# A two-layer block on eight cores: wider second gate product, filter outputs turned by DMA

**Profiler page.** The page is one execution under the profiler, slowest core; times in us unless marked ns, Lnnn a source line. Parts: engine busy times, 40 slices in busy tenths (PEclk is TensorE's granted clock), DMA queues, the critical chain, the costliest instruction groups (busy, mean ns, idle before and its releaser), DMA issues.

```text
span 3989.4 us, 62737 instructions; the slowest of 8 cores (3965.2 to 3989.4 us)
## 1 busy us (share of the span) xinstructions
PE 3528.3 (88%) x20791; PEld 1771.4 (44%) x20791; DVE 1816.5 (46%) x3829; ACT 1656.5 (42%) x3060; POOL 369.6 (9%) x568
## 2 busy tenths in 40 slices
PE   1066788999999999999999999999999999999789
PEld 0024334554455444554455444544455444544334
DVE  5425416661275406661275406651275406651343
ACT  2455336551365316551365316551364316541222
POOL 0010002000010002000010002000010002000100
PEclk6588799999999999999999999999999999999899
DMA  8999796955431463235431463235431463135213
GB/s 242 250 229 141 236 247 126 160 125 179 158 101 54 131 207 114 72 87 178 159 101 52 129 211 119 67 91 178 155 106 48 135 209 119 62 98 178 74 64 106
DMA packets 256718, 548.52 MB, mean 137 GB/s; under 512 B 172313, under 2 KB 172475, under 8 KB 224922
## 3 DMA queue, kind: packets, MB, share of 16 engines
q0 software_dynamic: 66176, 363.70, 32.1%
q1 hardware_dynamic: 189082, 164.04, 14.3%
q10 hardware_dynamic: 1152, 16.78, 1.4%
HBM read 514.38 MB, written 59.51 MB: 144 GB/s over the span
## 4 chain that ended last, share of the span: by engine, by line
PE 65%; DVE 11%; DMA 7%; DVEq 6%; issue 5%; ACT 4%; ACTq 2%; SPq 0%; another core or an unknown queue 0%; POOL 0%; POOLq 0%
PE psD L1326 21%; PE psD L1539 13%; PE psD L820 7%; PE psD L1702 5%; PE psD L841 3%; PE psX L1718 3%; PE psY L1718 3%; DVE z L1587 2%; DMA dqb<-w_d 2%; DMA s_wg<-qo 1%; PE psX L1299 1%; PE psY L245 1%; PE psX L245 1%; DVEq L1229 1%; PE psD L1452 1%
## 5 line engine op out<-in xcount | busy, mean ns | idle before, releaser
L1539 PE MATMUL psD<-ringq,yqf 128*128 128x512 fp8e4 x4096 | 997.7, 381 | 32.6 <-ACT tslc L1565 20.5
L1539 PEld LDWEIGHTS psD<-ringq,yqf 128*128 128x128 bf16 x4096 | 383.1, 98 | 393.6 <-issue 66.8
L1326 PE MATMUL psD<-ff,ring 128*128 128x512 bf16 x2048 | 462.9, 379 | 0.0
L820 PE MATMUL psD<-h,ring 128*128 128x512 bf16 x1536 | 370.3, 387 | 15.7 <-DMA ring<-w_v 6.6
L1336 ACT ACTIVATE hid<-psD,b1b 128x512 bf16<-128x512 f32 x128 | 87.9, 687 | 701.5 <-PE psD L1326 701.4
L1326 PEld LDWEIGHTS psD<-ff,ring 128*128 128x128 bf16 x2048 | 200.5, 98 | 241.7 <-issue 0.3
L1587 DVE SCALAR_TENSOR_TENSOR z<-psD,ystat,tslc 128x512 bf16<-128x512 f32 x256 | 191.9, 749 | 160.1 <-PE psD L1539 110.2
L1565 ACT ACTIVATE tslc<-psD,ystat 128x512 bf16<-128x512 f32 x256 | 175.6, 686 | 195.7 <-PE psD L1539 171.1
L1326 PE MATMUL psD<-h,ring 128*128 128x512 bf16 x1024 | 244.5, 382 | 1.0 <-DVE do_feat L263 1.0
L1326 PE MATMUL psD<-do_feat,ring 128*128 128x512 bf16 x1024 | 241.9, 379 | 0.0
L820 PEld LDWEIGHTS psD<-h,ring 128*128 128x128 bf16 x1536 | 149.8, 99 | 203.9 <-issue 36.0
(11 more groups left out here) (317 smaller groups left out, 5343.4 us busy)
## 6 DMA issues: line engine op xcount, KB each, us to landing
ring<-s_wf POOLq DMA_DIRECT2D x124, 1024.0 KB, 7.1
x<-x SPq DMA_DIRECT2D x16, 2048.0 KB, 11.7
ringq<-s_wg POOLq DMA_DIRECT2D x64, 512.0 KB, 3.6
ringq<-s_wu POOLq DMA_DIRECT2D x64, 512.0 KB, 3.5
ringq<-s_wd POOLq DMA_DIRECT2D x64, 512.0 KB, 3.9
ring<-s_cv POOLq DMA_DIRECT2D x48, 512.0 KB, 4.0
wsl<-w_g SPq DMA_DIRECT2D x8, 2048.0 KB, 33.2
s_wf<-w_f POOLq DMA_DIRECT2D x16, 1024.0 KB, 20.6
```

Source lines behind the costliest of these rows:

```text
L820: i = e.matmul(ps[b][:, :], sl[:, k * 512 + (m % 4) * 128:k * 512 + (m % 4) * 128 + 128], h[:, k * 512:(k + 1) * 512], start=(k == 0), sto ...
L1326: i = e.matmul(ps[b][:, :], chunk(sl, k), part(k), start=(k == 0), stop=(k == 31))
L1539: i = e.matmul(ps[b][:, :], yqf[it % 2][:, k * 512 + t2 * 128:k * 512 + t2 * 128 + 128], sl[:, k * 512:(k + 1) * 512], start=(k == 0), sto ...
```

**Old kernel.**

- time, median of 3 runs: 4009.97 us (4002.56 to 4551.71)
- span of the profiled execution, slowest core: 3989.4 us (cores 3965.2 to 3989.4)
- TensorE busy: 3528.3 us, 88% of the span
- VectorE / ScalarE / GpSimd busy: 46% / 42% / 9%
- share of the chain that ended last: PE 65%, DVE 11%, DMA 7%, ACT 4%
- DMA moved: 548.52 MB, 137 GB/s

**Task.**

```python
h = layernorm(x)
q, k, v = silu(causal_conv4(h @ W_q)), ...            # 4 heads of 256
delta = delta_rule(l2norm(q), l2norm(k), v, sigmoid(h @ W_b))
fir_s, fir_l = causal_conv3(v), causal_conv31(v)      # the two filters
hid = gelu(concat(h, fir_s, fir_l, delta) @ W_fuse1 + b_fuse1)   # 4096 -> 2048
logits = hid @ W_fuse2 + b_fuse2                      # 2048 -> 16
p0, p1, p2, pv = gate(logits)                         # per token and head
o = p0 * fir_s + p1 * fir_l + p2 * delta + pv * v
x = x + rmsnorm(o, norm_w) @ W_o
x = x + bitlinear_ffn(layernorm(x))                   # 1024 -> 4096 -> 1024, fp8
```

**Modification.** The second gate product takes a stationary operand of 128 columns instead of 16: `w2b` gets 112 zero columns at its end, and the matmul writes all 128 partitions of X0; the reader still takes 16 of them. (Columns 16 to 127 of the operand of block m hold the weights of later blocks, or the zeros.) The transposes of the filter outputs on TensorE are gone. SyncE's queue issues sixteen transposing DMAs per tile instead, from `ff` into two new buffers, `fs_tok` and `fl_tok`, that lie in the area at `rb`; they are issued between the load of the next tile's x and the transposes of the next tile's h, once the filters are done and the down product of the previous tile has read that area. VectorE mixes from these buffers. The waits that protected `ff` until the last transpose on TensorE now wait for the last of the DMAs.

```diff
-    "h_in": (1, 16), "do_in": (1, 16), "z_in": (4, 16),
+    "h_in": (1, 16), "do_in": (1, 16), "ff_in": (1, 16), "z_in": (4, 16),
...
-    nwrep, w2b, wbb = keep("nwrep", 256, BF16), keep("w2b", 256, BF16), keep("wbb", 32, BF16)
+    nwrep, w2b, wbb = keep("nwrep", 256, BF16), keep("w2b", 256 + 112, BF16), keep("wbb", 32, BF16)
...
+    fs_tok, fl_tok = at("fs_tok", rb, 4096), at("fl_tok", rb + 8, 4096)
...
-            if c in MIX_AT and mixes:
-                pe_mix(e, w, t - 1, MIX_AT.index(c))
...
         if (pi, m) == (2, 0) and t:
-            w.wait_ge(*s["fullY0"].at("fl", t - 1, NC - 1))
+            w.wait_ge(*s["ff_in"].at(t - 1, "fl", 7))
...
-        i = e.matmul(ps["X0"][0:16, :], w2b[:, m * 16:m * 16 + 16], hid[:, (m % 2) * 512:(m % 2) * 512 + 512],
+        i = e.matmul(ps["X0"][:, :], w2b[:, m * 16:m * 16 + 128], hid[:, (m % 2) * 512:(m % 2) * 512 + 512],
                      start=(m == 0), stop=(m == 15))
...
-    def pe_mix(e, w, it, c):
-        for b, name, off in (("X0", "fs", 0), ("Y0", "fl", 512)):
-            turn(e, w, b, [ff[:, m * FW + off + c * 128:m * FW + off + c * 128 + 128] for m in range(8)], name, it, c)
...
     def dve_mix(e, w, it, c):
-        for which, src in enumerate(("X0", "Y0", do_tok, v_tok)):
-            if which < 2:
-                w.wait_ge(*s["full" + src].at(("fs", "fl")[which], it, c))
+        w.wait_ge(*s["ff_in"].at(it, "fl", 7))
+        for which, src in enumerate((fs_tok, fl_tok, do_tok, v_tok)):
             for hh in range(H):
                 o, q = c * 1024 + hh * 256, c * 4 + hh
                 if which == 0:
-                    i = e.tensor_scalar(otok[:, o:o + 256], tb[src][:, hh * 256:(hh + 1) * 256], gt[:, q * 3:q * 3 + 1],
-                                        None, ALU.mult)
+                    i = e.tensor_scalar(otok[:, o:o + 256], src[:, o:o + 256], gt[:, q * 3:q * 3 + 1], None, ALU.mult)
                     continue
...
                 pe_logits(e, w, it)
-                for c in range(NC):
-                    pe_mix(e, w, it, c)
...
+    def sp_ff(e, w, t):
+        for m in range(8):
+            w.wait_ge(*s["fs"].at(t, m))
+        w.wait_ge(*s["fl"].at(t, NC - 1))
+        if t:
+            w.wait_ge(*s["full" + DOWN[1][NC - 1]].at("ffd", t - 1, 1, NC - 1))
+        else:
+            w.wait_ge(*s["fullD1"].at("wd"))
+        for name, dst, off in (("fs", fs_tok, 0), ("fl", fl_tok, 512)):
+            for m in range(8):
+                e.dma_start_transpose(ap(dst, m * 128, [[1024, NC], [1, 128]]),
+                                      ff[:, m * FW + off:m * FW + off + 512]).then_inc(*s["ff_in"].mark(t, name, m))
...
                 sp_x(e, w, it + 1)
+            sp_ff(e, w, it)
             if it == 0:
                 sp_d_quant(e, w)
```

More of the change, by code:

```diff
@@ L305, in pool_pre @@
     def pool_pre(e, w):
-        e.dma_start(w2b[:, :], w_f2[:, :]).then_inc(*s["constg"].mark(0))
+        e.dma_start(w2b[:, 0:256], w_f2[:, :]).then_inc(*s["constg"].mark(0))
         e.dma_start(wbb[:, :], w_b[:, :]).then_inc(*s["constg"].mark(1, slot=1))
@@ L426, in dve_pre @@
         e.memset(nhalf[:, :], -0.5)
+        e.memset(w2b[:, 256:368], 0.0)
         w.wait_ge(s["const"].sems[0], 16 * N_CONST)
@@ L780, in pe_beta @@
         i.then_inc(*s["fullX0"].mark("beta", t))
-    MIX_AT = (4, 7, 10, 13)
     KSQ_DVE = (0, 1, 2, 3)
@@ L1401, in dve_mix @@
                 if which == 0:
-                    i = e.tensor_scalar(otok[:, o:o + 256], tb[src][:, hh * 256:(hh + 1) * 256], gt[:, q * 3:q * 3 + 1],
-                                        None, ALU.mult)
+                    i = e.tensor_scalar(otok[:, o:o + 256], src[:, o:o + 256], gt[:, q * 3:q * 3 + 1], None, ALU.mult)
                     continue
-                part = tb[src][:, hh * 256:(hh + 1) * 256] if which == 1 else src[:, o:o + 256]
                 p = gsm[:, 48 + q:49 + q] if which == 3 else gt[:, q * 3 + which:q * 3 + which + 1]
-                i = e.scalar_tensor_tensor(otok[:, o:o + 256], part, p, otok[:, o:o + 256], ALU.mult, ALU.add)
-            if which < 2:
-                i.then_inc(*s["free" + src].mark())
+                i = e.scalar_tensor_tensor(otok[:, o:o + 256], src[:, o:o + 256], p, otok[:, o:o + 256], ALU.mult, ALU.add)
             if which < 3:
```

**Estimate beforehand.** TensorE was taken to set the time where the change acts; 12 us for the wide second product plus 25 us for the filter transposes make 37 us off 4010, so about 3972 us, range 3945 to 4000 us.

**Effect.** Change in run time: +3.2%.

The changed kernel takes 4136.74 us (median of 4 runs, 4117.62 to 4150.70). Run beside the kernel before it is slower, ratio 1.032 with a 95% interval of 1.029 to 1.035; 3.2% of 4010 us is some 129 us. The time forecast was 3972 us.

A forecast was written before the change was run, and what follows sets the result against it.

The forecast's parts named there:

- TensorE sets the time where the change acts: In the gate and projections, the chain of waits runs through TensorE without a gap for tens of microseconds.
- 12 us for the wide operand: Second gate product: each of 128 matmuls drops from 0.31 to 0.22 us exposed, saving about 12 us.
- 25 us for the transposes: Filter transposes leave TensorE: eight blocks per tile at 0.45 us, 3.6 us in each of seven tiles, 25 us.
- nothing would be gained in the last tile: Last tile, no projections: TensorE's wait for VectorE's mixing only moves to the output transposes; nothing counted.
- The step that failed: Sixteen transposing DMAs per tile during the gate: 46 to 114 us one after the other, within the gate's 117 us.
- one or two microseconds per tile come back: Per tile, one or two microseconds return as waits on other engines, partly paid by faster mixing on VectorE.
- The prediction's own way to the slower side: Transposes ahead of h take 114 us: h late, TensorE loses some 15 us in seven tiles, about 4080 us; chance 0.08.

**Why the prediction was wrong.**

What it had right. The prediction said that TensorE sets the time where the change acts and that its removed work is worth 12 us for the wide operand and 25 us for the transposes. With the wide operand alone the kernel took 0.997 of the time before (0.995 to 0.999), 12 us; with the whole change but without the transposing DMAs it took 0.990 (0.988 to 0.991), 41 us where 37 were forecast. That nothing would be gained in the last tile also held: the wait for the mixing stood before the output transposes instead, 31.1 us where the waits for the mixed result had been 26 in all.

The step that failed: "If the new ones take as long one after the other, they need 46 to 114 us; ... in practice they overlap", and with it that one or two microseconds per tile come back. It priced a transposing DMA by how long one took to land in the kernel before, 2.9 us alone and 7.1 beside weight loads, and asked only whether they end in time. In the changed kernel h landed in 35 us (median of one gate) instead of 7, and a weight load of the gate took 12.5 us (median) instead of 7.1. TensorE waited 96 us for h (9.8 before) and 61 us for the gate's weights (none before). To this came a cost that the prediction had no term for: the granted clock is low behind such waits (0.50 over the 5 us behind one of 11 us), and TensorE was busy 28.5 us longer than in the kernel that differs only by waiting until x has landed, with the same number of matmuls. The prediction's own way to the slower side, with a chance of 8% for over 2% slower, had h coming late in each tile and made it 4080 us; it named the contention with the gate's weight loads, but counted no wait for the weights and no clock. The measured time was 57 us above even that.

The main cause: the sixteen transposes are issued right behind the 2 MB load of the next tile's x on the same queue, while the gate's weights stream on another. There they overlap the end of that load, and 36 of 48 gates (six on each of eight cores) stalled: issuing the sixteen took 37 to 120 us instead of some 25, and weight packets that otherwise take 309 ns took 2 to 12 us. There are 208 to 607 of these long packets per core, against 2 to 12 before and up to 37 in other kernels without the new DMAs. On the profiled core the last of them start 57 to 114 us after the first transposing packet. It is shown three ways. Made to wait until x has landed, with nothing else changed, the same burst in the same place leaves the kernel at 0.992 of the time before (0.987 to 0.996) instead of 1.032, with 8 to 57 long packets and no gate stalled. Moved behind the transposes of h, and so away from the load, it leaves 0.993 (0.991 to 0.996) and 7 gates stalled. With another 2 MB load of x put right ahead of it there, the long packets come back (127 to 328 per core), 36 gates stall again, the sixteen transposes of the last tile take 75 to 116 us to issue on six of the eight cores instead of 23 to 27, and the ratio is 1.000 (0.996 to 1.005). Standing ahead of h in the queue is not the cause, as the first of these shows (it only passes a slowed burst on to h), nor is the DMAs' volume alone, since all three move the same bytes.

The Trainium skill, in "DMA: Bandwidth & Descriptors", section "Back-pressure in remote DMA", says that stalled writes stall the source engine's other queues too. It says so of transfers between cores. Here the transfers are local, and the trace shows something that looks like it: packets of GpSimd's queue that take up to 11.9 us beside transposes of SyncE's. Whether it is the same mechanism, no run here shows. The Trainium skill's "Advanced Engine Details and Errata", section "X-Bar Transpose (TRN2)", has transposing DMAs as fast as ordinary ones. The trace does not agree, and the measurement decides. Even undisturbed, sixteen transposes of 128 KB, 2 MB in all, took 23 us to issue in the last tile, where one ordinary load of 2 MB landed in 11.4 us (median); disturbed, single ones of 128 KB took up to 45.9 us to land on the profiled core, against 2.5 us at best.

What stays open: why a load right ahead matters. The runs show what sets the stall off and its price, not the mechanism, and the records do not name the engine of a packet. The overlap is neither enough each time (12 of 48 gates had it and did not stall) nor always needed (7 of 48 stalled with the load of x issued some 50 us earlier). Nor was it tried how much shorter or smaller the load must be.

**What to carry to other kernels.**

Work moved from the bottleneck engine to DMA is gained only if the DMA's neighbours are clean: price it by the state of the queues at the moment of issue, what is ahead on its own queue and what streams on the others, not by how long such a DMA took elsewhere. Give a burst of transposing DMAs a wait for the large load ahead of it to land; here that one wait was worth 4%. And ask of each added DMA both who stands behind it and whom it slows: two fifths of the new waits were for weights that the change never touched.

**What the runs showed of the hardware that was not expected.**

- Transposing DMAs and weight loads mostly get along (24 us for sixteen transposes of 128 KB in the middle of a gate, weight loads at 7 us). Where the transposes started while the last packets of a 2 MB load on their queue were still moving, three gates in four stalled: issuing the sixteen took 37 to 120 us, and single weight packets up to 11.9 us. The disturbance outlives its trigger: in one gate x had landed 14 us after its issue, and the transposes of h still took up to 44 us to land, the last of them 102 us after the issue of x.
- Where it lasts, the records count 112% of the 16 engines' time for 183 GB/s over 100 us; a full DMA share is no sign of moved bytes. In the kernel before, the 100 us behind the issue of x in the same gate had 56% for 189 GB/s.
- A wait of TensorE costs more than itself. Behind one of 11 us the granted clock was 0.50 (1.2 GHz) over the next 5 us and 0.89 over the 5 us after them; with 157 us of waits for h and the gate's weights TensorE was busy 28.5 us longer for the same number of matmuls than with 16.
- A matmul with 16 stationary columns costs its neighbours too. With 128 columns its own exposed time went from 0.31 to 0.22 us, and the block of 32 first-product matmuls after it from 7.01 to 6.91.
